# One score matmul for each head on 32-row groups, x loaded first, and the feed-forward's first weights loaded a stage early

## The edit

Layer 0's scores are computed by four matmuls on 32 rows each, one for each head, into four PSUM banks, of which there is now one set in place of two sets of two; the keys are kept without zeros. The scores of unit u+2 stand behind the transposes of u in layer 0. The third part of v and the folding of the selection's keys move from ahead of the loop to slots 1, 2, 4, 6 and 8 of block 0. x is loaded ahead of the context and normalised ahead of the key drains; GpSimd starts its mixing matrices once two weight loads have landed. The feed-forward's first two raw weights (Wg, Wu, Wd) get buffers that both stages share, and are loaded in slot 3 of attention 0's last block; its end no longer waits for the last store, and the readers of that store wait for it themselves (that of the feed-forward's residual is in the diff). Tensors are padded to other offsets, and some are shared between stages to make the room.

```diff
-PAIR = (2, 1)
+ROWS = (4, 2)
 
 
...
+
+def place(stack, nc, name, shape, dt=F32):
+
+    t = stack.enter_context(nc.sbuf_tensor(name, shape, dt))
+    if 0 < 4 * math.prod(shape[1:]) % 64 <= 32:
+        stack.enter_context(nc.sbuf_tensor(name + "_rest", [P, 8], F32))
+    return t
...
+    room = {name: sb(name, [P] + shape, kinds.get(name, F32)) for name, shape in shapes.items()}
+
+    room["share"] = room["best2"]
+    return room
 
 
...
+    def later(b, k):
+
+        if layer or b:
+            return []
+        return [("v", 0, v_at(2, 0))] if k == 1 else [("fold", 0, LATER_FOLD.index(k))] if k in LATER_FOLD else []
...
-    late = values(2) + ([] if layer else [("fold", 0, c) for c in range(DC)])
+    late = values(2) if layer else []
...
-            sel0 = sb("sel0", [P, 4, TILES, PICKS])
-            room0 = choice_room(lambda name, *how: sb("first_" + name, *how))
+
+            sb("room_of_wq_s", [P, 2 * D])
+            sel0, room0 = shared["sel"], shared["room"]
             stats0, mv0 = sb("stats0", [P, TILES, 6]), sb("mv0", [P, TILES, 2])
             std0, rstd0, shift0 = (sb(n, [P, TILES]) for n in ("std0", "rstd0", "shift0"))
...
+        kz = sb("kz", [P, FT, CTX])
         v = sb("v", [P, len(SEGMENTS), GROUPS, VW])
...
+
+        R, SETS = ROWS[layer], 4 // ROWS[layer]
+        score = [ps(f"score{i}", [P, R, 512]) for i in range(SETS)]
+        head_at = lambda j: (j % R, j // R)
         pt = ps("pt", [P, 512])
...
+                    sp.dma_start(xin[:, :, :], rows_of(x_in[0])).then_inc(z["x_loaded"], 16)
                     for c in range(DC):
                         sp.dma_start(ctx_k[:, c, :, :], a["ctxT"][:, c * P:(c + 1) * P, :].rearrange("b p s -> p b s")).then_inc(z["ctx_loaded"], 16)
                     sp.dma_start(wk[:, :, :], pieces(a["wkT0"])).then_inc(z["wk_loaded0"], 16)
                     sp.dma_start(bk[:, :], a["bk0"]).then_inc(z["bk_loaded"], 16)
-                sp.dma_start(xin[:, :, :], rows_of(x_in[0])).then_inc(z["x_loaded"], 16)
+                if layer:
+                    sp.dma_start(xin[:, :, :], rows_of(x_in[0])).then_inc(z["x_loaded"], 16)
                 if not layer:
                     sp.dma_start(ctx_r[:, :, :], a["ctxR"].rearrange("(c p) s -> p c s", p=P)).then_inc(z["rest_loaded"], 16)
                 if layer:
...
-                        sp.dma_start(rows_of(x_out[b]), xres[:, :, :]).then_inc(z["stored"], 16)
+                        sp.dma_start(rows_of(x_out[b]), xres[:, :, :]).then_inc(z["stored"] if b + 1 < BLOCKS else s["x1_stored"], 16)
...
+                        if not layer and b == BLOCKS - 1 and k == 3:
+
+                            sp.wait_ge(z["q_done"], BLOCKS * FT)
+                            for i in range(2):
+                                for n, name in enumerate(("Wg", "Wu")):
+                                    sp.dma_start(shared["w1"][i][:, n, :, :], a[name][i]).then_inc(s["raw_first"], 16)
+                                sp.dma_start(shared["w2"][i][:, :], a["Wd"][i]).then_inc(s["raw_first"], 16)
                         if not layer and (b, k) == FIRST_LOAD:
 
...
-                sp.wait_ge(z["stored"], (BLOCKS - layer) * 16)
+                sp.wait_ge(z["stored"], (BLOCKS - 1) * 16)
...
                         pe.wait_ge(z["k_done"], FT)
                     else:
                         pe.wait_ge(z[f"k_again{g}"], 16)
-                    if u >= 2:
-                        pe.wait_ge(z["exp_done"], (u - 1) * GH)
+                    if u >= SETS:
+                        pe.wait_ge(z["exp_done"], (u - SETS + 1) * GH)
                     for f in range(g * CG, (g + 1) * CG):
-                        for r in range(2):
-                            rows, spot = slice(64 * r, 64 * (r + 1)), f % CG
-                            last = pe.matmul(score[u % 2][:, r, spot * CTX:(spot + PAIR[layer]) * CTX],
-                                             qT[rows, f, t * P:(t + 1) * P], kz[rows, f, :, :], start=True, stop=True)
+                        for r in range(R):
+                            rows, spot = slice(dk * r, dk * (r + 1)), f % CG
+                            last = pe.matmul(score[u % SETS][:, r, spot * CTX:(spot + 1) * CTX],
+                                             qT[rows, f, t * P:(t + 1) * P], kz[rows, f, :], start=True, stop=True)
                     last.then_inc(z["scored"], 1)
 
...
                         u = b * UNITS + k
-                        if u + 2 < ALL:
+                        if u + 2 < ALL and layer:
                             scores(u + 2)
                         if u < ALL:
                             turn(u)
+                        if u + 2 < ALL and not layer:
+                            scores(u + 2)
                         if 0 < u <= ALL:
...
-                        if not layer:
-                            act.wait_ge(z["masks"], 2)
-                        for j in range(PAIR[layer]):
-                            form = {} if layer else {"scale": half_mask[:, j:j + 1], "bias": half_bias[:, i, j:j + 1]}
-                            last = act.activation(kz[:, i, j, :], bank[:, 0:CTX], ACT.Identity, **form)
-                        last.then_inc(z["k_first"], 1)
+                        if layer:
+                            act.copy(kz[:, i, :], bank[:, 0:CTX]).then_inc(z["k_first"], 1)
+                        else:
+                            act.wait_ge(z["bk_loaded"], 16)
...
                         r, spot = head_at(j)
-                        act.activation(probs[u % 3][:, j, :], score[u % 2][:, r, spot * CTX:(spot + 1) * CTX], ACT.Exp,
-                                       bias=mx[:, u % 2, 2 * r + spot:2 * r + spot + 1]).then_inc(z["exp_done"], 1)
+                        act.activation(probs[u % 3][:, j, :], score[u % SETS][:, r, spot * CTX:(spot + 1) * CTX], ACT.Exp,
+                                       bias=mx[:, u % 2, r * (GH // R) + spot:r * (GH // R) + spot + 1]).then_inc(z["exp_done"], 1)
 
...
                 else:
+                    deviations_of(0)
+                    rows_normalised(0, range(TILES))
                     for what in first[:FT]:
                         drain(*what)
-                    deviations_of(0)
-                    rows_normalised(0, range(TILES))
                     act.wait_ge(z["bq_loaded"], 16)
                     act.mul(bqs[:, :], bq[:, :], scale).then_inc(z["bqs_done"], 1)
...
-                if not layer:
-                    dve.wait_ge(z["id_step"], 2)
-                    dve.tensor_reduce(half_mask[:, :], ident[:, :].rearrange("p (r j k) -> p j r k", r=2, j=2), AX.XY, ALU.add).then_inc(z["masks"], 1)
-                    dve.wait_ge(z["masks"], 1)
-                    dve.wait_ge(z["bk_loaded"], 16)
-                    dve.tensor_tensor(half_bias[:, :, :], bk[:, :].unsqueeze(2).broadcast_to([P, FT, 2]),
-                                      half_mask[:, :].unsqueeze(1).broadcast_to([P, FT, 2]), ALU.mult).then_inc(z["masks"], 1)
-                    dve.wait_ge(z["masks"], 2)
-
                 def rows_statistics(b, tiles):
...
                         dve.wait_ge(z["k_first"], i + 1)
-                        for j in range(PAIR[layer]):
-                            out, src = kz_next[:, i, j, :], bank[:, CTX:2 * CTX]
-                            if layer:
-                                last = dve.tensor_copy(out, src)
-                            else:
-                                last = dve.tensor_scalar(out, src, half_mask[:, j:j + 1], half_bias[:, i, j:j + 1], ALU.mult, ALU.add)
+                        out, src = kz_next[:, i, :], bank[:, CTX:2 * CTX]
+                        if layer:
+                            last = dve.tensor_copy(out, src)
+                        else:
+                            dve.wait_ge(z["bk_loaded"], 16)
+                            last = dve.tensor_scalar(out, src, bk[:, i:i + 1], None, ALU.add)
                         last.then_inc(z["k_done"], 1)
                     elif kind == "v":
...
                     dve.wait_ge(z["scored"], u + 1)
-                    sc = score[u % 2][:, :, 0:2 * CTX].rearrange("p r (q k) -> p r q k", q=2)
-                    dve.tensor_reduce(mx[:, u % 2, :].rearrange("p (r q) -> p r q", r=2), sc, AX.X, ALU.max,
+                    sc = score[u % SETS][:, :, 0:GH // R * CTX].rearrange("p r (q k) -> p r q k", q=GH // R)
+                    dve.tensor_reduce(mx[:, u % 2, :].rearrange("p (r q) -> p r q", r=R), sc, AX.X, ALU.max,
                                       negate=True).then_inc(z["top_ready"], 1)
...
                               allow_small_or_imprecise_dtypes=True).then_inc(zf["ranks_made"], 1)
+
+                    pool.wait_ge(z["wv_loaded0"], 16)
+                    pool.wait_ge(z["raw1"], 16)
                     mixing_matrices(pool, a, s, z, ident, by, bw, bt)
...
-        sb = lambda name, shape, dt=F32: ctx.enter_context(nc.sbuf_tensor(f"{pre}_{name}", shape, dt))
```

(75 more changed lines are left out.)

13 lines of the change are left out of this document (6 added, 7 removed).

## The program it belongs to

```python
# _L0_xattn_ref
q = _split_heads(queries @ w_q.T + b_q)
k = _split_heads(keys @ w_k.T + b_k)
v = _split_heads(values @ w_v.T + b_v)
scores = jnp.einsum('bhqd,bhkd->bhqk', q, k) / jnp.sqrt(jnp.asarray(D_K, q.dtype))
weights = jax.nn.softmax(scores, axis=-1)
attn = jnp.einsum('bhqk,bhkd->bhqd', weights, v)
...
return merged @ w_o.T + b_o
# _L0_ffn_ref
...
mlp = jax.nn.silu(hidden_states @ Wg + bg) * (hidden_states @ Wu + bu) @ Wd + bd
return mlp + experts_states
# the whole
x = x + _L0_xattn_ref(_layernorm(x), ctx, ctx, ...)
x = x + _L0_ffn_ref(_layernorm(x), ...)
x = x + _L1_xattn_ref(_layernorm(x), ctx, ...)
x = x + _L1_ffn_ref(_layernorm(x), ...)
```

## Baseline

| what | us |
|---|---|
| time, median of 3 | 4464.97 |
| the profiled execution's own time | 4466.64 |
| its span | 4464.9 |
| TensorE busy over the span | 4282.5 (96%) |
| layer 0's first scores issued by TensorE at | 59.5 |
| last matmul of attention 0 / first of feed-forward 0 begins at | 752.0 / 767.2 |
| TensorE busy with scores, 60 to 740 us | 106 |
| a unit's maximum (VectorE) / its four exponentials (ScalarE) | 0.79 / 1.23 |

### Its profile

How to read it: one execution, slowest core, us unless ns; L and a number is a source line. 1 busy time by engine, 2 the same in 40 slices (tenths; PEclk the granted TensorE clock), 3 DMA queues, 4 the chain that set the end, 5 groups by cost and what they waited for, 6 DMA issues and landing times. The chain is left out here.

```text
span 4464.9 us, 59524 instructions
## 1 busy us (share of the span) xinstructions
PE 4282.5 (96%) x21688; PEld 3455.8 (77%) x21688; DVE 2212.9 (50%) x5593; ACT 1536.6 (34%) x3176; POOL 446.5 (10%) x495
## 2 busy tenths in 40 slices
PE   6999998999999999999999999899999998999999
PEld 4767766778888888888888887677777777888887
DVE  3434464787666666666666662334434442222222
ACT  3565554242221212121221211444444442222322
POOL 8888600000000000000000000000000000000000
PEclk7999999999999999999999999899999999999999
DMA  7675735766464646545464665200100015010000
GB/s 194 153 203 133 236 117 212 252 229 237 155 205 152 202 171 197 184 153 208 153 204 145 204 219 167 67 18 29 39 31 29 29 38 189 28 56 28 28 28 38
DMA packets 189068, 598.30 MB, mean 134 GB/s; under 512 B 27912, under 2 KB 40408, under 8 KB 161036
## 3 DMA queue, kind: packets, MB, share of 16 engines
q1 hardware_dynamic: 174860, 544.56, 35.6%
q0 software_dynamic: 13952, 50.34, 5.2%
HBM read 486.76 MB, written 107.10 MB: 133 GB/s over the span
## 5 line engine op out<-in xcount | busy, mean ns | idle before, releaser
L177 PE MATMUL ff_acc<-ff_w_s,ff_hid_s 128*128 128x512 f32 x3072 | 755.8, 395 | 0.0
L177 PEld LDWEIGHTS ff_acc<-ff_w_s,ff_hid_s 128*128 128x128 f32 x3072 | 569.7, 189 | 118.6
L177 PE MATMUL ff_work<-both_xnT,ff_w_s 128*128 128x512 f32 x2304 | 562.8, 397 | 12.3 <-DVE ff_w_s L1797 12.3
L177 PE MATMUL ff_work<-ff_xnT_s,ff_w_s 128*128 128x512 f32 x2304 | 543.4, 389 | 0.5 <-issue 0.5
L177 PEld LDWEIGHTS ff_work<-both_xnT,ff_w_s 128*128 128x128 f32 x2304 | 434.8, 189 | 117.6 <-DVE ff_w_s L1797 12.7
L177 PEld LDWEIGHTS ff_work<-ff_xnT_s,ff_w_s 128*128 128x128 f32 x2304 | 432.4, 188 | 90.9 <-issue 1.3
L1807 DVE TENSOR_TENSOR ff_hid_s<-ff_hid,ff_hid_s 128x512 fp32r<-128x512 f32 x256 | 177.0, 691 | 610.6 <-ACT ff_hid_s L1719 610.3
L177 PE MATMUL ff_acc<-ff_wcon,both_room 128*128 128x512 f32 x1536 | 378.3, 395 | 0.0
L927 PE MATMUL at_mixed<-at_v,at_ptS 128*128 128x66 f32 (+5 forms) x2560 | 329.7, 277 | 21.9 <-ACT at_ptS L1060 21.9
L1742 ACT ACTIVATE ff_silu<-ff_work,ff_bg 128x512 f32<-128x512 f32 x128 | 88.2, 689 | 748.9 <-PE ff_work L177 748.8
L927 PEld LDWEIGHTS at_mixed<-at_v,at_ptS 128*128 128x128 f32 (+1 forms) x2560 | 323.1, 200 | 27.3 <-ACT at_ptS L1060 27.3
(11 more groups left out here) (261 smaller groups left out, 5899.9 us busy)
## 6 DMA issues: line engine op xcount, KB each, us to landing
ff_w_s<-scratch_w1s SPq DMA_DIRECT2D x112, 1024.0 KB, 4.8
ff_w_s<-scratch_w2s SPq DMA_DIRECT2D x224, 512.0 KB, 3.6
ff_w_s<-scratch_w1s SPq DMA_DIRECT2D x112, 512.0 KB, 4.1
at_bw<-in_up_w POOLq DMA_DIRECT2D x44, 512.0 KB, 5.7
at_bw<-in_down_w POOLq DMA_DIRECT2D x44, 512.0 KB, 6.2
scratch_w1s<-ff_w_s SPq DMA_DIRECT2D x16, 1024.0 KB, 4.9
scratch_w2s<-ff_w_s SPq DMA_DIRECT2D x32, 512.0 KB, 5.1
both_xin<-scratch_x SPq DMA_DIRECT2D x9, 1024.0 KB, 4.9
```

The source lines that it names most:

```text
L177: last = pe.matmul(out, lhsT(x), rhs(y), start=start and k == 0, stop=stop and k == 2)
```

## Timing with the edit

Faster: a run takes 0.81% less time than it did.

The changed kernel takes 4429.9 us (median of 4 executions, 4422.87 to 4436.12); the kernel before, on the same chip, 4463.77 us. The ratio is 0.9919, with a 95% interval of 0.9907 to 0.9931. It is faster by 34 us (medians), and the span of the profiled execution is 35.4 us shorter (4464.9 and 4429.5 us).

What follows compares the result with a forecast made beforehand. The prediction took TensorE to set the pace in layer 0's attention. Its terms, 26 for scores - 7 for the single set + 10 for the boundary + 4 for the start = 33 us, gave 4432 us, range 4412 to 4453.

Steps and rivals of the forecast that it cites:

- Scores: Layer 0's attention: four 32-row matmuls replace two padded 64-row ones, saving 0.2 us a unit, 26 us.
- the single set of banks: Layer 0's attention: the next scores wait for the last exponentials, a charge of 7 us.
- Boundary: Attention 0 to feed-forward: without store and load waits, first matmul 8.5 us earlier, clock perhaps 1.5 us, together 10 us.
- the 1.5 us: First feed-forward matmuls, 24 records at a low clock: the shorter pause gives back perhaps 1.5 us.
- Start: Kernel start: x first frees the transposes, against 1 MB more ahead of the key weights; GpSimd's waiting eases that; 4 us net.
- The rest of the kernel keeps its work: Outside layer 0's attention, over 3,690 us: work unchanged, with no term in the sum.
- The way to a slower kernel: Layer 0's scores: 32-row matmuls don't overlap, about 1.1 us, ending at about 4496 us; chance of slower 0.06.

Runs made afterwards that it cites:

- The start alone: The kernel before, with only x loaded first and normalised ahead of the key drains, and GpSimd's two waits: 4461.6 us, ratio 0.9997.

## Looking back

### Why the prediction was right in its sum, though not in its terms

It said 4432 us, and the measured median was 4429.9 us (ratio 0.9919, interval 0.9907 to 0.9931). That the sum came so close is luck: three of its terms were too large, and a fourth part of the gain had no term.

**The main cause.** The 35 us have four parts, and the largest is the cheaper scores of layer 0. With the scores' part alone (32-row matmuls, keys without zeros, one set of banks, new order of work) the kernel took 4454.4 us against 4467.1 us (ratio 0.9979, 0.9967 to 0.9992): 13 us by the medians, 14.6 us between the profiled executions, and 16.8 us in a fit over all executions to one clock. The second is the padding between tensors: without it the changed kernel took 4441.3 us, and its profiled execution was 10.3 us longer. The third is the boundary between attention 0 and the feed-forward: with it put back the kernel took 4440.7 us, as TensorE's pause went from 6.26 to 12.07 us. These two and the changed kernel were run beside different executions of the kernel before; with each set against its own, the padding is worth 8.0 us and the boundary 7.4 us. The start alone gave nothing that can be measured (ratio 0.9997, 0.9987 to 1.0006).

**Scores: 26 us foreseen, less 7 us for the single set of banks.** The mechanism was right. Four 32-row matmuls overlap, their eight records span 0.54 us where four of 64 rows spanned 0.79 us, and TensorE's time on scores fell from 106.0 to 72.5 us, 0.26 us a unit against the 0.2 us that was assumed; where units follow each other with few fillers, one comes every 3.19 us in place of 3.40. The Trainium skill, page "TensorE: Matmul & The Clock Gate", section "The mechanism", says that matmuls on different row groups run at the same time. The trace agrees that they overlap: a 32-row record lasts at least 0.29 us (median 0.39 us), and eight of them fit into 0.54 us. Of these 33.5 us, 13.4 us shortened the loop when the part was run alone (666.7 to 653.3 us), and 12.1 us in the changed kernel. The prediction blamed the single set of banks for what would be missing, as waits for the exponentials. With the old matmuls, one set and the new order the kernel took 4462.7 against 4467.1 us (ratio 0.9994, 0.9977 to 1.001), and the loop 665.3 against 666.7 us, but the clock was at half speed for 17 us less of that loop, 8.5 us of work; so 7 us are missing in the loop, and 5 us in the fit. The size was about right, then, but not the way: the scores waited 5.3 us for the exponentials, other waits became shorter, and all idle time together rose by 0.9 us. How much is the set's and how much the new order's was not parted. The term that the prediction didn't have is the clock: with the scores alone, TensorE ran at half speed for 102.4 us of the loop against 78.5 us, 12 us of work. In the changed kernel it was 85.3 us, and there the loop's idle time rose by 13.1 us (39.4 to 52.5 us), of which 7.1 us ended with the load of a folded weight. So 26 - 7 = 19 us were foreseen for the scores, and 13 to 17 us came.

**Boundary: 10 us foreseen, some 7 measured.** That the pause was the store's landing and then the weights' load was right. The size was off: the pause fell by 6.0 us, not 8.5. What is left, 6.26 us, is the last drain (0.69 us), the change of stage, and the cast and the split that the first matmul needs (1.04 and 1.22 us), which no earlier load removes. The first loads of the feed-forward, put into attention's last block, also had a price that the prediction left out: from the last scores to the last output matmul it took 30.1 to 31.0 us in the three kernels with them and 28.1 to 29.0 us in the five without, in part a wait for a folded weight (2.3 us against 0.6 us). Over the whole stretch from the last scores to the feed-forward's first matmul the traces show 3 to 5 us gained, the times some 7; the difference stays open. Nor did the clock clearly give back the 1.5 us: the same 24 records took 7.64 us behind the shorter pause and 8.28 us before, but 7.6 to 8.2 us in the three kernels with the shorter pause and 7.8 to 8.3 us in the five with the longer.

**Start: 4 us foreseen, 12.8 us earlier at the first scores, at most 2 us at the end.** The two effects that it named, x early and 1 MB more ahead of the key weights, cancel. With both, and GpSimd's loads beside them, against the kernel with the scores' part alone, the key weights landed at 20.3 us in place of 15.3 us, the transposes' pause was gone, and the first scores stood at 55.3 in place of 55.0 us. 4.5 us of the 12.8 came with the lighter key drains of the scores' part, which the prediction left out (2.2 us of these are splits of weights that took less time for an open reason). The rest is GpSimd's wait, named in the prediction as a help without a number: with that wait taken out the key weights landed at 20.3 us in place of 10.7 us. But the time at the end hardly moved with it (4430.0 against 4429.9 us, in different sets of runs; 5 us worse without the wait in the fit). The delayed mixing matrices met block 5, where the DMA engines are 93% busy, and TensorE lost there what it had gained: the same stretch took 41 us against 32 us. The Trainium skill, page "DMA: Bandwidth & Descriptors", section "Issuing engines are not separate DMA queues", says that loads issued by different engines still share the same DMA engines. Both ends of this exchange agree: the key weights' load took 16.7 us beside GpSimd's loads and 7.1 us without, and TensorE waited 6.0 us for a folded weight in block 5.

**"The rest of the kernel keeps its work": true, but its time changed.** The work is the same, but not its durations, and the prediction gave the padding no term. The last stage, from the first to the last matmul on the folded weights (tile ff_wcon), took 717.2 us in three kernels with padding and 720.4 us in five without it; the matmuls' median went from 396 to 394 ns. Over all stages the padding is worth 8.0 us by the medians and 9.5 us in the fit (ratios 0.9919 with and 0.995 without, intervals 0.9907 to 0.9931 and 0.9932 to 0.9967), and behind attention 0, where no work changed, its 7.6 us in the profiles cover the 7.2 us gained. That the start address of an operand is what counts is an inference from the rule in the diff (32 bytes more behind a tensor whose size leaves 1 to 32 bytes over a multiple of 64); which operand it is was not tried.

The way to a slower kernel, 32-row matmuls that don't overlap, didn't occur: 0.54 us a unit, not 1.1.

### What to carry to other kernels

Zeros that pad heads into pairs cost TensorE time: here four matmuls of 32 rows took 0.54 us where two padded ones of 64 rows took 0.79 us. What an engine is spared must be followed to the end of the loop: here 33.5 us of TensorE time became 12 us. A load that is moved, later to speed the start or earlier to shorten a pause, has a second price, where it then lands (9 us in block 5, and 2 to 3 us at the end of attention 0); and a helper that only moves tensors by 32 bytes belongs in the sum like any other part, to be taken from one stage whose work didn't change.

### What the runs showed of the hardware

- The layout of tensors alone changes matmuls of 128x512: minimum and median 387 and 394 ns against 391 and 396 ns, 2.8 us over 1536 records (375.5 against 378.3 us), and the same minimum and median in every kernel of either kind.
- Twice as many weight loads, of 32 rows in place of 64, cost hardly more together: 42.2 us against 40.5 us in the loop.
- Four 32-row matmuls on different row groups, of two records each: eight records of at least 0.29 us each (median 0.39 us) span 0.54 us.
- Two streams of 0.5 to 1 MB loads beside each other: the key weights' load took 16.7 us from issue to landing with GpSimd's stream beside it, and 7.1 us without.
